# Last stage of a four-layer kernel: the order of GpSimd's, VectorE's, ScalarE's and TensorE's work in a turn changed, x's rounding buffers doubled

## The edit

Only the last stage is touched. `xgrid` and `xstep` get a second buffer each. In a turn VectorE now does multiply(n), scales_x(n+3), finish(n-2), round_x(n+2), round_h(n), and GpSimd does divide_h(n), divide_x(n+3), deviation(n-2), scale_h(n), scale_x(n+2). TensorE now transposes h of pair n-1 first, then x of pair n+1, then does the two products. ScalarE now copies the transposed x and h, makes the steps for h and for x, and applies silu after that. The rounding of x gets a semaphore of its own.

```diff
--- before.py
+++ after.py
@@ -1688,7 +1688,7 @@
         N = TILES // 2
         XB, HB = 2 * D // BLK, 2 * FF // BLK
         x = sb("x", [P, 2, D])
-        xgrid, xstep = sb("xgrid", [P, 2 * D]), sb("xstep", [P, 2 * D])
+        xgrid, xstep = sb("xgrid", [P, 2, 2 * D]), sb("xstep", [P, 2, 2 * D])
         xs = sb("xs", [P, 2, 2, XB])
         xT = sb("xT", [P, 2 * P])
         h = sb("h", [P, 2, 2 * FF])
@@ -1703,8 +1703,8 @@
         (xs_ok, xt_ok, xgrid_ok, x_ok, xT_ps, xT_ok, gu_ps, silu_ok, h_ok, hs_ok, ht_ok, grid_ok, hq_ok, hT_ps, hT_ok, y_ps, y_ok) = (
             sem(w) for w in ("xs_ok", "xt_ok", "xgrid_ok", "x_ok", "xT_ps", "xT_ok", "gu_ps", "silu_ok", "h_ok", "hs_ok", "ht_ok",
                              "grid_ok", "hq_ok", "hT_ps", "hT_ok", "y_ps", "y_ok"))
-        (chain_x, chain_h, stats_ok, gate_v, var_ok, chain_g, bias_ok, o_ok, xbig_ok, hbig_ok) = (
-            sem(w) for w in ("chain_x", "chain_h", "stats_ok", "gate_v", "var_ok", "chain_g", "bias_ok", "o_ok", "xbig_ok", "hbig_ok"))
+        (chain_x, chain_h, stats_ok, gate_v, var_ok, chain_g, bias_ok, o_ok, xbig_ok, hbig_ok, chain_r) = (
+            sem(w) for w in ("chain_x", "chain_h", "stats_ok", "gate_v", "var_ok", "chain_g", "bias_ok", "o_ok", "xbig_ok", "hbig_ok", "chain_r"))
         STEPS = SCALE_STEPS + GRID_STEPS
         stored = [sem("stored0"), sem("stored1")]
         b_gate, b_up, b_hT = m.ps2[0], m.ps2[1], m.ps2[2]
@@ -1740,11 +1740,13 @@
 
             @block.tensor
             def _(pe):
-                def widen(n):
+                def turn_x(n):
                     pe.wait_ge(x_ok, n + 1)
                     for j in range(2):
                         k = pe.transpose(b_xT[:, j * P:(j + 1) * P], x[:, j, :], m.ident[:])
                     k.then_inc(xT_ps, 1)
+
+                def widen(n):
                     pe.wait_ge(xT_ok, n + 1)
                     wait(pe, h_ok, n)
                     for k, bank in enumerate((b_gate, b_up)):
@@ -1753,13 +1755,15 @@
                                            start=True, stop=True)
                     mm.then_inc(gu_ps, 1)
 
-                def narrow(n):
+                def turn_h(n):
                     pe.wait_ge(hq_ok, n + 1)
                     wait(pe, hT_ok, n)
                     for j in range(2):
                         for c, (lo, hi) in cuts:
                             k = pe.transpose(b_hT[0:hi - lo, j, c * P:(c + 1) * P], hq[:, j, lo:hi], m.ident[:])
                     k.then_inc(hT_ps, 1)
+
+                def narrow(n):
                     pe.wait_ge(hT_ok, n + 1)
                     wait(pe, y_ok, n)
                     for j in range(2):
@@ -1769,27 +1773,35 @@
                     mm.then_inc(y_ps, 1)
 
                 def step(n, q):
+                    if there(n, -1):
+                        turn_h(n - 1)
                     if there(n, 1):
+                        turn_x(n + 1)
                         widen(n + 1)
                     if there(n, -1):
                         narrow(n - 1)
 
+                turn_x(0)
                 widen(0)
                 over_pairs(pe, step)
+                turn_h(N - 1)
                 narrow(N - 1)
 
             @block.scalar
             def _(act):
+                def keep_x(n):
+                    act.wait_ge(xT_ps, n + 1)
+                    wait(act, gu_ps, n)
+                    act.activation(xT[:], b_xT[:, 0:2 * P], ACT.Copy).then_inc(xT_ok, 1)
+
                 def activate(n, q):
-                    act.wait_ge(xT_ps, n + 1)
-                    act.activation(xT[:], b_xT[:, 0:2 * P], ACT.Copy).then_inc(xT_ok, 1)
                     act.wait_ge(gu_ps, n + 1)
                     wait(act, ht_ok, n - 1)
                     act.activation(h[:, q, :].rearrange("p (j f) -> p j f", f=FF), b_gate[:, :, 0:FF], ACT.Silu).then_inc(silu_ok, 1)
 
-                def magnify_x(n):
+                def magnify_x(n, q):
                     act.wait_ge(xt_ok, n + 1)
-                    magnify(act, xstep[:], xgrid[:], xbig_ok)
+                    magnify(act, xstep[:, q], xgrid[:, q], xbig_ok)
 
                 def magnify_h(n):
                     act.wait_ge(ht_ok, n + 1)
@@ -1811,19 +1823,22 @@
 
                 def step(n, q):
                     if there(n, 1):
-                        activate(n + 1, 1 - q)
-                    magnify_h(n)
+                        keep_x(n + 1)
                     if there(n, -1):
                         keep_h(n - 1)
+                    magnify_h(n)
                     if there(n, 3):
-                        magnify_x(n + 3)
+                        magnify_x(n + 3, 1 - q)
+                    if there(n, 1):
+                        activate(n + 1, 1 - q)
                     if there(n, -3):
                         layernorm_out(n - 3, 1 - q)
 
-                magnify_x(0)
-                magnify_x(1)
+                magnify_x(0, 0)
+                magnify_x(1, 1)
+                keep_x(0)
                 activate(0, 0)
-                magnify_x(2)
+                magnify_x(2, 0)
                 over_pairs(act, step)
                 keep_h(N - 1)
                 for n in range(N - 3, N):
@@ -1833,14 +1848,14 @@
             def _(g):
                 def divide_x(n, q):
                     g.wait_ge(xs_ok, n + 1)
-                    wait(g, x_ok, n)
-                    by_scale(g, xgrid[:], m.x_all[:, bass.ds(n * 2, 2), :].rearrange("p n d -> p (n d)"), xs[:, q, 1, :]).then_inc(xt_ok, 1)
+                    wait(g, x_ok, n - 1)
+                    by_scale(g, xgrid[:, q], m.x_all[:, bass.ds(n * 2, 2), :].rearrange("p n d -> p (n d)"), xs[:, q, 1, :]).then_inc(xt_ok, 1)
 
                 def scale_x(n, q):
 
                     g.wait_ge(xgrid_ok, n + 1)
                     wait(g, xT_ps, n)
-                    by_scale(g, x[:].rearrange("p j d -> p (j d)"), xgrid[:], xs[:, q, 0, :]).then_inc(x_ok, 1)
+                    by_scale(g, x[:].rearrange("p j d -> p (j d)"), xgrid[:, q], xs[:, q, 0, :]).then_inc(x_ok, 1)
 
                 def divide_h(n, q):
                     g.wait_ge(hs_ok, n + 1)
@@ -1867,17 +1882,17 @@
 
                 def step(n, q):
                     divide_h(n, q)
+                    if there(n, 3):
+                        divide_x(n + 3, 1 - q)
+                    if there(n, -2):
+                        deviation(n - 2)
+                    scale_h(n, q)
                     if there(n, 2):
                         scale_x(n + 2, q)
-                    if there(n, 3):
-                        divide_x(n + 3, 1 - q)
-                    scale_h(n, q)
-                    if there(n, -2):
-                        deviation(n - 2)
 
                 divide_x(0, 0)
+                divide_x(1, 1)
                 scale_x(0, 0)
-                divide_x(1, 1)
                 scale_x(1, 1)
                 divide_x(2, 0)
                 over_pairs(g, step)
@@ -1891,12 +1906,12 @@
                         pass
                     else:
                         v.wait_ge(x_ok, n - 1)
-                    block_scales(v, Chain(v, chain_x, times(v, n, STEPS)), m.x_all[:, bass.ds(n * 2, 2), :].rearrange("p n d -> p (n d)"),
+                    block_scales(v, Chain(v, chain_x, times(v, n, SCALE_STEPS)), m.x_all[:, bass.ds(n * 2, 2), :].rearrange("p n d -> p (n d)"),
                                  xs[:, q], XB, done=xs_ok)
 
-                def round_x(n):
+                def round_x(n, q):
                     v.wait_ge(xbig_ok, n + 1)
-                    round_by(v, Chain(v, chain_x, times(v, n, STEPS) + SCALE_STEPS), xgrid[:], xstep[:], xgrid_ok)
+                    round_by(v, Chain(v, chain_r, times(v, n, GRID_STEPS)), xgrid[:, q], xstep[:, q], xgrid_ok)
 
                 def multiply(n, q):
                     hn = h[:, q, :].rearrange("p (j f) -> p j f", f=FF)
@@ -1928,18 +1943,18 @@
 
                 def step(n, q):
                     multiply(n, q)
-                    if there(n, 2):
-                        round_x(n + 2)
                     if there(n, 3):
                         scales_x(n + 3, 1 - q)
                     if there(n, -2):
                         finish(n - 2, q)
+                    if there(n, 2):
+                        round_x(n + 2, q)
                     round_h(n)
 
                 scales_x(0, 0)
-                round_x(0)
                 scales_x(1, 1)
-                round_x(1)
+                round_x(0, 0)
+                round_x(1, 1)
                 scales_x(2, 0)
                 over_pairs(v, step)
                 finish(N - 2, 0)
```

## The computation

```python
_GRID = [0.0, 0.5, 1.0, 1.5, 2.0, 3.0, 4.0, 6.0]
def fp4_quant_dequant(x):
    xb = x.reshape(shape[:-1] + (shape[-1] // 16, 16))
    scale = jnp.maximum(jnp.max(jnp.abs(xb), axis=-1, keepdims=True) / 6.0, 1e-12)
    xn = xb / scale
    q = _GRID[nearest(|xn|)] * jnp.sign(xn) * scale
    return q.reshape(shape)
def fp4_linear(x, w):
    return einsum('bsk,nk->bsn', fp4_quant_dequant(x), fp4_quant_dequant(w))
gate, y = fp4_linear(x, w_gate), fp4_linear(x, w_up)      # 128 -> 352
h = jax.nn.silu(gate) * y
x = layernorm(x + fp4_linear(h, w_down))                  # 352 -> 128
```

## Baseline

| what | value |
|---|---|
| time, median of 3 | 2569.9 us |
| the profiled execution's own time, and the span of its records | 2571.92 us, 2569.9 us |
| mean granted TensorE clock over the span | 0.967 of full speed |
| whole span, busy: PE, VectorE (DVE), ScalarE (ACT), GpSimd (POOL) | 88%, 78%, 61%, 43% |
| 2340 to 2440 us, in the last stage, busy: PE, DVE, ACT, POOL | 68.12, 92.13, 42.02, 62.17 us of 100 |
| the same stretch, granted TensorE clock | 0.88 |
| VectorE between 2350 and 2530 us, waited for the h steps of ScalarE | 2.3 us in 5 of 20 turns, longest 0.8 us |
| VectorE's tensor_scalar of the h scales (L204, 128x44), mean | 186 ns |
| GpSimd's scale-back of h (L246 f_hq, 128x704), mean | 1385 ns |
| ScalarE's silu (L1788) and copy of the transposed x (L1785), mean | 757 and 383 ns |
| GpSimd's products of 256 columns (L246 f_x, f_xgrid), mean | 618 and 620 ns |
| start of f_x products from 2353.7 to 2522.0 us | 20 of them, 8.86 us apart |

### One profiled run, no edit

The page is one execution under the profiler, slowest core; times in us unless marked ns, Lnnn a source line. Parts: engine busy times, 40 slices in busy tenths (PEclk is TensorE's granted clock), DMA queues, the critical chain, the costliest instruction groups (busy, mean ns, idle before and its releaser), DMA issues. The chain is left out here.

```text
span 2569.9 us, 57561 instructions
## 1 busy us (share of the span) xinstructions
PE 2249.2 (88%) x16717; PEld 1547.1 (60%) x16717; DVE 2012.2 (78%) x4930; ACT 1574.4 (61%) x4232; POOL 1109.8 (43%) x1827
## 2 busy tenths in 40 slices
PE   2999999999999999998989578898888889956665
PEld 1777777777777777776646345555555555534444
DVE  6788887788888878875545478888888888759997
ACT  2666666666666666664323258778878877734443
POOL 1444444444444444446611344444444444235665
PEclk9999999999999999999989779999999999988888
DMA  7200000000000000000122100000000000000000
GB/s 223 79 1 0 0 0 0 0 0 0 0 0 0 0 0 0 0 1 32 50 73 74 36 7 7 5 6 6 4 6 6 4 6 4 2 0 17 14 14 21
DMA packets 49546, 44.87 MB, mean 17 GB/s; under 512 B 6528, under 2 KB 40512, under 8 KB 49472
## 3 DMA queue, kind: packets, MB, share of 16 engines
q1 hardware_dynamic: 42256, 29.65, 3.9%
q0 software_dynamic: 6016, 13.64, 1.8%
q10 hardware_dynamic: 1200, 0.67, 0.1%
HBM read 24.02 MB, written 19.92 MB: 17 GB/s over the span
## 5 line engine op out<-in xcount | busy, mean ns | idle before, releaser
L484 POOL TENSOR_TENSOR a_probs<-a_probs,a_rden 128x256 f32<-128x256 f32 (+1 forms) x512 | 412.2, 826 | 643.7 <-DVE a_rden L524 643.7
L445 ACT ACTIVATE a_probs<-a_masked,a_nmax 128x128 f32<-128x128 f32 (+1 forms) x1024 | 450.5, 448 | 1.2 <-DVE a_nmax L518 1.2
L1613 DVE TENSOR_REDUCE q_nmax<-ps 128x2 f32<-128x512 f32 x512 | 346.0, 687 | 49.4 <-PE ps L1230 45.6
L513 DVE TENSOR_TENSOR a_masked<-ps,a_mask 128x768 f32<-128x768 f32 x256 | 244.9, 957 | 157.8 <-PE ps L363 148.2
L431 ACT ACTIVATE a_qkT<-ps 128x512 f32<-128x512 f32 x256 | 152.9, 597 | 324.9 <-PE ps L353 324.9
L1384 ACT ACTIVATE gate_up<-ps 128x512 f32<-128x512 f32 x512 | 294.2, 596 | 54.9 <-PE ps L1255 49.1
L518 DVE TENSOR_REDUCE a_nmax<-a_masked 128x2 f32<-128x256 f32 (+1 forms) x512 | 259.1, 548 | 8.9
L1230 PE MATMUL ps<-pool_a 128*128 128x256 bf16 x1024 | 199.6, 277 | 74.7 <-DVE q_nmax L1613 62.9
L363 PE MATMUL ps<-a_qkT 64*128 64x128 f32 (+1 forms) x2048 | 237.4, 350 | 1.4 <-ACT a_qkT L431 1.4
L387 PE MATMUL ps<-a_pT,pool_a 128*64 128x256 f32 (+1 forms) x2048 | 222.9, 338 | 1.7 <-DVE a_pT L530 1.2
L373 PE MATMUL ps<-ident,a_probs 128*128 128x128 f32 x1536 | 209.7, 273 | 0.1
(11 more groups left out here) (270 smaller groups left out, 4770.0 us busy)
## 6 DMA issues: line engine op xcount, KB each, us to landing
sorted_x<-pool_a SPq DMA_DIRECT2D x5, 1024.0 KB, 9.9
e_x<-sorted_x SPq DMA_DIRECT2D x80, 64.0 KB, 1.8
sorted_y<-e_y POOLq DMA_DIRECT2D x40, 128.0 KB, 2.2
gate_up<-in_gate_up SPq DMA_DIRECT2D x1, 4096.0 KB, 13.6
out<-f_o SPq DMA_DIRECT2D x32, 128.0 KB, 1.8
sorted_x<-b_rows,slot POOLq DMA_INDIRECT x64
sorted_x<-pool_a SPq DMA_DIRECT2D x16, 64.0 KB, 1.5
q_y_rows<-sorted_y,q_at POOLq DMA_INDIRECT x64, 2.6
```

Of the source, the lines that this page charges most:

```text
L445: e = act.activation(probs[:, c % 2, g, part], masked[:, c % 2, g, part], ACT.Exp, bias=nmax[:, c % 2, w, g:g + 1], accum_out=den[:, c % 2 ...
L484: g.tensor_tensor(part, part, spread(rden[:, c % 2, w, :], (w + 1) * P), ALU.mult).then_inc(p_ok, 1)
L513: v.tensor_tensor(masked[:, c % 2], b_s[:, :, 0:COLS], across(row, 2), ALU.add).then_inc(masked_ok, 1)
L1613: v.tensor_reduce(nmax[:, :, h], b_rows[h % 2].rearrange("p (w t) -> p w t", w=WIN), AX.X, ALU.max, negate=True).then_inc(max_ok, 1)
```

## On the chip

Change in run time: +2.2%.

The changed kernel takes 2627.4 us (median of 4 executions, 2625.41 to 2628.4), against 2570.47 us before: a ratio of 1.0218, 95% interval 1.0205 to 1.0231. The 57 us are lost in the last stage. Its loop takes 10.75 us a turn (18 starts of `f_veps` from 2345.2 to 2528.0 us), against 8.81 us before (22 starts from 2342.0 to 2527.1 us); 32 turns of 1.9 us more are 62 us.

What follows compares the result with a forecast made beforehand. The prediction took VectorE to bound the last stage's turn of 8.86 us. Lower-clock turns add 8 us, the rest takes off 2 us, summing to plus 4 to 6 us: 2574 us, 8 times in 10 between 2552 and 2590.

Steps and rivals of the forecast that it cites:

- TensorE's chain of 7.0 us: Last stage: scale-back of h, transposes, copy, widen and silu take 7.0 us from a turn's start, hidden under 8.8 us.
- The held tensor_scalar: VectorE's tensor_scalar of x's scales, beside GpSimd's division of h: held about 1.05 us instead of 0.64, plus 0.4 us.
- TensorE's chain at the lower clock: Last stage: the chain reaches about 10 us in a fifth to a quarter of 32 turns, costing 8 us.
- The held time: VectorE beside GpSimd: 0.64 us a turn lost on x's second rounding, 0.47 on x's scales; 0.64 regained, 0.4 and 0.15 added.

## Afterwards

### Why the prediction was wrong

The forecast was 2574 us, with 2552 to 2590 us as range, and slower had the largest chance, 0.40; measured were 2627.4 us against 2570.5 us. The side was right, the size was missed by far, and the reason is one move that the forecast left out.

**The main cause: a loop through three engines, GpSimd, TensorE and ScalarE.** GpSimd's deviation of pair n-2 (four small operations of the layernorm) writes `rs` and `bias`, which are single buffers, so it waits until ScalarE's output step of pair n-3 (`layernorm_out`) has read them. The change put that output step last in ScalarE's turn, behind silu; silu needs widen, the first product of the pair; widen stands on TensorE behind the transposes of h, which need GpSimd's scale-back of h; and the change put that scale-back behind deviation. Each engine works in order, so every turn had to run the circle once: 10.27 us in one turn followed link by link in the trace, 10.75 us in the mean, against 8.81 us a turn before. GpSimd stood 4.6 us a turn ahead of deviation (77.7 us in 17 turns), where before the change it didn't wait there. Moving only deviation back behind the scale-back gave 2574.2 us, a ratio of 1.0008 to the kernel before: the whole loss is gone. Taking widen and silu out of the circle instead, by the output step ahead of silu, gave back 36 of the 57 us. In the kernel before, deviation ahead of the scale-back cost 0.77% alone, the new order of TensorE and ScalarE 0.55% alone, both together 2.41%: 1.1% is the loop over the sum of its parts.

**The step that failed.** The forecast set the scale-back of h at the start of VectorE's next turn, 1.5 us with its own time, and built TensorE's chain of 7.0 us (about 10 us at the lower clock) on it. That holds for the kernel before, where nothing stands between the roundings of h and the scale-back. The change set deviation in between, with its wait for the output step. The forecast never names deviation: neither its 1.5 us nor its wait stood in the sum, and the wait came to 4.6 us a turn. With it, that chain isn't a line that ends at silu but a circle that comes back to its own start.

**The second cost of the same move.** Deviation ahead of the scale-back also costs where TensorE doesn't wait for the scale-back and no circle closes: 0.77%, about 20 us, in the kernel before. There the scale-back and the division of h came later and lay over VectorE's work, which was held 1.90 us a turn for 1.10 us, with the second rounding of x at 1491 ns for 1062 and the first tensor_scalar of h's scales at 791 ns for 186. In the changed kernel with the output step ahead of silu 0.65% were left, where the one with deviation last had 0.08%. There VectorE wasn't held longer, but waited 0.66 us a turn for silu instead of 0.19 us: 32 turns of the difference are 15 us, and the two times differ by 17 us. A shorter circle was left in that kernel, through ScalarE's copies and the steps for h, so this second figure isn't the price of the place alone. In both kernels deviation's own operations ran beside VectorE's two-input roundings and were held, the power for 1078 and 1345 ns against 693. The forecast had nothing for this.

**The held tensor_scalar: right.** The forecast said that moving x's scales beside GpSimd's division of h gives back what taking the roundings away brings, since a tensor_scalar with one input is held as well, for about 1.05 us. In the changed kernel with only the output step moved ahead of silu it took 1.08 us. In the changed kernel with deviation last, the two tensor_scalars of x were held 1.08 us a turn in all (the first took 415 ns, the last 1011 ns), where before rounding and scales were held 1.10 us. In the changed kernel itself the first took 0.76 us, as the loop had moved the engines against each other; there the last step of h's scales was held instead, 1165 ns for 186, by the scale-back of h. The Trainium skill, page "SBUF — State Buffer", section "SBUF: two separate sides", calls the ports that VectorE and GpSimd share an exclusive lock: the one that starts first keeps it for the whole instruction, and on VectorE's side operations in a 2-port mode want it as those with two SBUF inputs do. The trace agrees for the tensor_scalar beside GpSimd's large products: one of 0.91 us began inside GpSimd's division and ended 0.04 us after it, while the reduction of h (886 ns in all kernels) ran beside GpSimd's products without delay. It doesn't agree for GpSimd's power on 128x2, inside which a tensor_scalar of 128x44 began in every turn of the kernel before and took 186 ns, while GpSimd's scale-back held one of the same shape for 1165 ns; there the measurement stands.

**TensorE's chain at the lower clock: right in kind.** The forecast counted 8 us for turns in which the longer chain, about 10 us, comes out at silu too late. In the changed kernel with deviation last, in a turn in which widen took 5.06 us, silu ended 10.1 us after the start of VectorE's first product. Over its trace VectorE waited 3.7 us in 20 turns for silu, 6 us for 32 turns. With the new orders of TensorE and ScalarE alone in the kernel before it waited 14.5 us in 19 turns, and that kernel took 15 us more than the one before.

**Without the loop the forecast was near, in part by luck.** It forecast 4 to 6 us more than before; the changed kernel with deviation last took 2.1 us more than the kernel before in the same runs (2574.24 against 2572.11 us, a ratio of 0.9999 to 1.0018). The held time came out as forecast, about as before, and the chain cost 6 us instead of 8, so the parts as read add up to about 5 us, above the measured difference, which itself is hardly clear of zero.

**What stays open.** The loop contains widen, and its 8 products took 5.7 us in the mean, where at the high clock they take 2.6 us. Eight transposes a turn, added to fill TensorE's wait, raised the granted clock only from 0.80 and 0.79 to 0.82 and 0.85, and the time fell by 13 us. That points to the lower clock as a part of the loss, in a loop that hides nothing; it wasn't isolated, and neither was its size. A second buffer for `rs` and `bias` wasn't tried.

### What to carry to other kernels

Before an operation is moved ahead of another on one engine, write down every wait that it carries, those for a buffer to come free too, and follow each through the in-order queues of the other engines: if the way comes back to what now stands behind it, the circle has a length, and where that is longer than the old turn it is the new turn, as here 10.75 us for 8.81. Of a change that reorders several engines, look at the moves in pairs, as here 28 us of the 62 that two moves cost in the kernel before came only from having both. Moving VectorE's two-input roundings away from a long GpSimd product gained nothing here, as a tensor_scalar came to lie beside it and was held as long.

### What the runs showed of the hardware

- GpSimd's small operations are held by VectorE's large ones as well: in the changed kernel with the output step ahead of silu a power on 128x2 took 1345 ns beside roundings of 128x704, and 693 ns in the kernel before, an addition 805 ns instead of 195 ns, while those roundings stayed at 884 and 892 ns. In one turn the addition ended 0.06 us after the rounding inside which it began.
- The same power didn't hold a tensor_scalar that began inside it: in the kernel before the first step of h's scales kept its 186 ns in every turn, begun 0.05 to 0.15 us behind the power's start.
- TensorE's granted clock from 2340 to 2440 and from 2440 to 2530 us fell from 0.88 and 0.87 to 0.79 and 0.76 with only the orders of TensorE and ScalarE changed. The longest wait on TensorE between 2350 and 2530 us was 2.5 us before, 2.7 us with the new orders alone, and 3.5 us in the changed kernel, at 0.80 and 0.79; so the longest wait alone doesn't order them, and what lowered the clock isn't shown. The clock is either 2.4 or 1.2 GHz: widen took 2.63 us or 5.05 us. The Trainium skill, page "TensorE: Matmul & The Clock Gate", section "What's actually happening", says that the throttled state is the default and that activity releases it; filling the wait with transposes moved the clock that way, but only to 0.82 and 0.85.
